# The feed-forward layer on the 1561 chosen rows, with the selection moved into the last graph layer and a threshold search over score bits

## The edit

The stages `norm` and `split_weights` ahead of the feed-forward layer are gone. In the third `sage` layer TensorE now transposes each finished tile into rows of 125 nodes, between the products of the next tile; VectorE normalises them, takes their score and writes a row of 513 numbers (normalised, normalised plus x, score) that goes to DRAM, while normalised plus x goes to the output. The feed-forward weights are loaded and split in this layer as well. The loops over tiles on TensorE, VectorE and the load queue are written out for this layer.

`ffn_chosen` replaces `ffn1`. It finds the 1561st score by eight rounds that each fix four bits of it (three in the first), each with a comparison of all scores with up to 15 candidates on VectorE and a sum over the partitions on TensorE. The chosen rows are numbered, GpSimd gathers them in 13 slots of 125 rows, and they are worked on in groups of 4, 4, 4 and 1 slots; the last slot holds 61 rows that count. GpSimd scatters the results of each slot to the output. The diff shows the new lines; `ffn1` is removed whole.

```diff
+DIGITS = [(28, 7)] + [(s, 15) for s in range(24, -1, -4)]
...
+        if tail:
+            rr, raw, junk = tail.rr, s.sb("raw", [B, 4]), s.sb("junk", [B, D])
...
+            row_turned, row_var, row_dev, row_ready, rown = (s.sem(n) for n in ("row_turned", "row_var", "row_dev", "row_ready", "row_steps"))
+            ends = [min(NB, T * (t + 1) // B) for t in range(NT)]
+            ROWS = [(e0, e1 - e0) for e0, e1 in zip([0] + ends, ends)]
...
+                def store_rows(t):
+                    j, n = ROWS[t]
+                    sp.wait_ge(row_ready, t + 1)
+                    for p in HALVES:
+                        for to, from_ in ((dram.rows2, rr[p, 0:n, :]), (tail.out, rr[p, 0:n, D:2 * D])):
+                            sp.dma_start(to[B * j:B * (j + n), :].rearrange("(i p) f -> p i f", p=B)[p], from_).then_inc(tail.stored[t % 2], 16)
...
+                    sp.dma_start(f1.rearrange("p (k m) -> p k m", k=KH), rows128(tail.i.w1)).then_inc(w_in, 16)
+                    sp.dma_start(f2.rearrange("p (k m) -> p k m", m=D), rows128(tail.i.w2)).then_inc(w_in, 16)
+                    for to, from_ in tail.small:
+                        sp.dma_start(to, from_).then_inc(small_in, 16)
+                for t in range(1, NT):
...
                     for g in range(SG):
                         sp.wait_ge(adj_used, SG * (t - 1) + g + 1)
                         load(t, g)
+                    if t >= 2:
+                        store_rows(t - 2)
+                store_rows(NT - 2)
+                store_rows(NT - 1)
...
+                def rows(t):
+                    j, n = ROWS[t]
+                    pe.wait_ge(own, DVE_N * (t + 1) + 1)
+                    if t:
+                        pe.wait_ge(row_ready, t)
+                    for i in range(n):
+                        for h in range(KH):
+                            ins = nc.tensor.transpose(bank(i)[:, half(h)], c.xT[:, h, B * (j + i):B * (j + i + 1)], c.ident[:])
+                    ins.then_inc(row_turned, 1)
...
                     for g in range(SG):
+                        if tail and g == 2 and t:
+                            rows(t - 1)
...
+                if tail:
+                    for t in range(NT):
+                        tile(t, t % 2)
+                    rows(NT - 1)
...
+                    act.wait_ge(w_in, 32)
+                    for f, W in ((f1, tail.w1), (f2, tail.w2)):
+                        nc.scalar.activation(W[0], f, ACT.Copy, scale=WS).then_inc(w_high, 1)
+                    for t in range(NT):
+                        n = ROWS[t][1]
+                        act.wait_ge(row_var, t + 1)
+                        nc.scalar.activation(dev[:, 0:n], mv[:, 0:n, 1], ACT.Sqrt, bias=c.eps5[0:B, 0:1]).then_inc(row_dev, 1)
...
+                def rows(t):
+                    j, n = ROWS[t]
+                    dve.wait_ge(row_turned, t + 1)
+                    if t:
+                        dve.wait_ge(tail.stored[(t - 1) % 2], 64 * ((t - 1) // 2 + 1))
+                    for i in range(n):
+                        ins = v.bn_stats(stats[:, i, :], bank(i))
+                    rstep(ins)
+                    for i in range(n):
+                        ins = v.bn_aggr(mv[:, i, :], stats[:, i, :])
+                    ins.then_inc(row_var, 1)
+                    dve.wait_ge(row_dev, t + 1)
+                    dve.wait_ge(row_var, t + 1)
+                    rstep(v.reciprocal(rs[:, 0:n], dev[:, 0:n]))
+                    for i in range(n):
+                        ins = v.tensor_scalar(rr[:, i, 0:D], bank(i), mv[:, i, 0:1], rs[:, i:i + 1], ALU.subtract, ALU.mult)
+                    rstep(ins)
+                    for i in range(n):
+                        v.tensor_tensor(rr[:, i, D:2 * D], rr[:, i, 0:D], bank(i), ALU.add)
+                    for i in range(n):
+                        ins = v.scalar_tensor_tensor(junk[:], rr[:, i, 0:D], 1.0, tail.wr[:], ALU.mult, ALU.mult, accum_out=raw[:, i:i + 1])
+                        rstep(ins)
+                    v.tensor_scalar(tail.score[:, j:j + n], raw[:, 0:n], tail.br[:, 0:1], None, ALU.add)
+                    v.tensor_scalar(rr[:, 0:n, 2 * D], raw[:, 0:n], tail.br[:, 0:1], None, ALU.add).then_inc(row_ready, 1)
...
+def ffn_chosen(nc, c, tail, dram, out):
...
+    SLOTS = -(-TOPK // B)
+    REST = TOPK - B * (SLOTS - 1)
+    GROUPS = [(k, min(4, SLOTS - k)) for k in range(0, SLOTS, 4)]
+    FAR = 4096.0
...
+                step(v.tensor_scalar(over[:, 0, :], tail.score[:], 0.0, None, ALU.is_ge))
+                v.tensor_reduce(part[:, 0:1], over[:, 0, :], AX.X, ALU.add).then_inc(parts, 1)
+                step(v.tensor_scalar(sgn[:], total(0)[:, 0:1], float(TOPK), None, ALU.is_ge))
+                v.tensor_scalar(want[:], sgn[:], float(2 * TOPK - N - 1), float(N - TOPK + 1), ALU.mult, ALU.add)
+                step(v.tensor_scalar(sgn[:], sgn[:], 2.0, 1.0, ALU.mult, ALU.subtract))
+                step(v.tensor_scalar(flip[:], tail.score[:], sgn[:, 0:1], None, ALU.mult))
+                for n, (shift, k) in enumerate(DIGITS):
+                    step(v.tensor_tensor(cand[:, 0:k], tail.digits[:, n, 0:k], pre[:].to_broadcast([B, k]), ALU.bitwise_or))
+                    step(v.tensor_tensor(over[:, 0:k, :], flip[:].unsqueeze(1).to_broadcast([B, k, NB]),
+                                         cand[:, 0:k].bitcast(F32).unsqueeze(2).to_broadcast([B, k, NB]), ALU.is_ge))
+                    v.tensor_reduce(part[:, 0:k], over[:, 0:k, :], AX.X, ALU.add).then_inc(parts, 1)
+                    step(v.tensor_scalar(junk[:, 0:k], total(n + 1)[:, 0:k], want[:, 0:1], None, ALU.is_ge, ALU.add, accum_out=digit[:]))
+                    step(v.tensor_scalar(more[:], digit[:], float(1 << shift), None, ALU.mult))
+                    step(v.tensor_tensor(pre[:], pre[:], more[:], ALU.bitwise_or))
+                step(v.tensor_tensor(cut[:], pre[:].bitcast(F32), sgn[:], ALU.mult))
+                v.tensor_scalar(mask[:, 0:NB], tail.score[:], cut[:, 0:1], None, ALU.is_gt)
+                v.tensor_scalar(mask[:, NB:2 * NB], tail.score[:], cut[:, 0:1], None, ALU.is_equal).then_inc(masks, 1)
+                dve.wait_ge(ranked, 1)
+                step(v.tensor_copy(pos[:], ps[3][0:B, 0:2 * NB]))
+                step(v.tensor_tensor_scan(off[:], pos[:], pos[:], 0.0, ALU.add, ALU.max))
+                step(v.tensor_tensor(off[:], off[:], pos[:], ALU.subtract))
+                step(v.tensor_tensor(pos[:], off[:], ps[2][0:B, 0:2 * NB], ALU.add))
+                step(v.scalar_tensor_tensor(pos[:], pos[:], FAR + 1.0, mask[:], ALU.subtract, ALU.mult))
+                step(v.scalar_tensor_tensor(lo[:], pos[:, 0:NB], FAR, pos[:, NB:2 * NB], ALU.add, ALU.add))
+                step(v.tensor_scalar(hi[:], lo[:], (B - 1) / 2.0, 1.0 / B, ALU.subtract, ALU.mult))
+                step(v.tensor_scalar(hi_r[:], hi[:], ROUND, None, ALU.add))
+                step(v.tensor_scalar(hi[:], hi_r[:], ROUND, None, ALU.subtract))
+                step(v.scalar_tensor_tensor(lo[:], hi[:], -float(B), lo[:], ALU.mult, ALU.add))
+                step(v.tensor_tensor(oh_hi[:], hi[:].unsqueeze(2).to_broadcast([B, NB, SLOTS]),
+                                     c.row[0:B, 0:SLOTS].unsqueeze(1).to_broadcast([B, NB, SLOTS]), ALU.is_equal))
+                v.tensor_scalar(who[:, :, 0, :], oh_hi[:], c.col[0:B, 0:1], None, ALU.mult)
+                step(v.tensor_tensor(who[:, :, 1, :], oh_hi[:], c.row[0:B, 0:NB].unsqueeze(2).to_broadcast([B, NB, SLOTS]), ALU.mult))
+                for j in range(0, NB, 5):
+                    v.tensor_tensor(oh_lo[:, j:j + 5, :], lo[:, j:j + 5].unsqueeze(2).to_broadcast([B, 5, B]),
+                                    c.row[0:B, 0:B].unsqueeze(1).to_broadcast([B, 5, B]), ALU.is_equal).then_inc(hot, 1)
+                dve.wait_ge(named, 1)
+                step(v.tensor_copy(node_j[:], ps[4][0:B, SLOTS:2 * SLOTS]))
+                step(v.scalar_tensor_tensor(node[:], node_j[:], float(B), ps[4][0:B, 0:SLOTS], ALU.mult, ALU.add))
+                v.tensor_copy(idx[:], node[:]).then_inc(idx_ready, 1)
...
+                def lows(g):
+                    dve.wait_ge(x_high, g + 1)
+                    for h in range(KH):
+                        ins = v.tensor_tensor(xl[:, h, at(g)], ps[6 + h][:, 0:wide(g)], xh[:, h, at(g)], ALU.subtract)
+                    ins.then_inc(x_low, 1)
+                def finish(k):
+                    dve.wait_ge(f2, k + 1)
+                    if k >= 2:
+                        dve.wait_ge(y_out, k - 1)
+                    v.scalar_tensor_tensor(y[:, k % 2, :], ps[4 + k % 2][0:B, 0:D], 1.0 / WS, tail.b2[:], ALU.mult, ALU.add).then_inc(evacuated, 1)
+                    dve.wait_ge(evacuated, k + 1)
+                    v.scalar_tensor_tensor(ob[:, k, :], y[:, k % 2, :], rows[:, k, 2 * D:2 * D + 1], rows[:, k, D:2 * D], ALU.mult, ALU.add).then_inc(y_out, 1)
+                lows(0)
+                for g, (first, n) in enumerate(GROUPS):
```

(176 more changed lines are left out.)

91 lines of the change are left out of this document (37 added, 54 removed).

## The program it belongs to

```python
# N = 3125, D = 256, H = 1024
x = x + _L1_gnn_ref(...) + _L1_mix_ref(...)
x = x + _L1_ffn_ref(_layernorm(x, axis=-1)[None], ...)[0]

def _L1_ffn_ref(x, attention_mask, wr, br, w1, b1, w2, b2):
    weights = (jnp.einsum('bsd,do->bso', x, wr) + br)[..., 0]
    k = max(1, int(CAPACITY * s))            # CAPACITY = 0.5
    kk = k - 1 if k > 1 else 1               # 1561
    _, idx = jax.lax.top_k(weights, k)
    sel_idx = idx[:, :kk]
    sel = jnp.take_along_axis(x, sel_idx[:, :, None], axis=1)
    h = jax.nn.gelu(jnp.einsum('bkd,dh->bkh', sel, w1) + b1)
    y = jnp.einsum('bkh,hd->bkd', h, w2) + b2
    y = y * jnp.take_along_axis(weights, sel_idx, axis=1)[..., None]
    processed = jnp.zeros_like(x).at[batch_idx, sel_idx].set(y)
    return processed + x
```

## Baseline

| | |
|---|---|
| time, median of 3 | 2247.16 us (2247.13 to 2251.39) |
| the profiled execution | 2252.55 us, its span 2250.8 us |
| TensorE busy | 1764.1 us (78%) |
| VectorE busy | 1300.4 us (58%) |
| GpSimd busy | 1116.5 us (50%) |
| ScalarE busy | 595.4 us (26%) |
| DMA, mean over the span | 102 GB/s |

### Its profile

How to read it: one execution, slowest core, us unless ns; L and a number is a source line. 1 busy time by engine, 2 the same in 40 slices (tenths; PEclk the granted TensorE clock), 3 DMA queues, 4 the chain that set the end, 5 groups by cost and what they waited for, 6 DMA issues and landing times. The chain is left out here.

```text
span 2250.8 us, 25718 instructions
## 1 busy us (share of the span) xinstructions
PE 1764.1 (78%) x8446; PEld 1034.2 (46%) x8446; DVE 1300.4 (58%) x2672; ACT 595.4 (26%) x940; POOL 1116.5 (50%) x888
## 2 busy tenths in 40 slices
PE   7984554544553869999999619799989999997996
PEld 6962222222222654555554418655565565544543
DVE  6878866776764457777777404645541231125996
ACT  4001111110110136666666211312120010003453
POOL 0768787887875868888888767000000000000344
PEclk9557787867775559999999757899999999997998
DMA  6347788878876212221210200344325433521002
GB/s 173 85 135 197 213 225 217 226 220 219 226 204 165 57 30 45 35 34 34 34 34 5 68 1 2 63 102 107 93 60 130 127 83 100 129 70 38 1 4 82
DMA packets 193284, 229.07 MB, mean 102 GB/s; under 512 B 66688, under 2 KB 174292, under 8 KB 187811
## 3 DMA queue, kind: packets, MB, share of 16 engines
q1 hardware_dynamic: 126001, 172.58, 29.1%
q0 software_dynamic: 67200, 55.46, 11.1%
HBM read 148.81 MB, written 78.24 MB: 101 GB/s over the span
## 5 line engine op out<-in xcount | busy, mean ns | idle before, releaser
L715 POOL DMA_INDIRECT adjacency<-all_cell_val,all_cell_idx x400 | 519.4, 1299 | 151.9 <-issue 120.9
L281 POOL DMA_INDIRECT edge_ring<-b_rows,all_src_idx x400 | 493.9, 1235 | 186.8 <-issue 169.4
L1755 POOL TENSOR_TENSOR ffn_hl<-ffn_hid,ffn_hh 128x448 f16<-128x448 f32 x56 | 70.2, 1256 | 742.6 <-ACT ffn_hid L1772 742.5
L1568 PE MATMUL bank<-sage_adj,sage_zh 125*128 125x448 f16 x1050 | 370.1, 352 | 3.4 <-DVE sage_zl L1622 3.4
L1568 PE MATMUL bank<-sage_adj,sage_zl 125*128 125x448 f16 x1050 | 370.0, 352 | 0.0
L535 DVE SCALAR_TENSOR_TENSOR edge_ring<-edge_ring,w_keep 125x256 f32<-125x256 f32 x399 | 192.9, 483 | 128.8 <-DMA edge_ring<-b_rows,all_src_idx 109.0
L1214 ACT ACTIVATE bank<-bank,w_shift,w_scale 128x448 f32<-128x448 f32 x224 | 147.1, 697 | 76.7 <-PE bank L728 69.8
L1645 DVE TENSOR_TENSOR sage_u<-bank,w_rd 128x448 f32<-128x448 f32 x42 | 26.2, 624 | 236.2 <-PE bank L1573 233.4
L1568 PEld LDWEIGHTS bank<-sage_adj,sage_zh 125*128 125x128 f16 x1050 | 102.6, 98 | 101.8 <-issue 8.0
L1568 PEld LDWEIGHTS bank<-sage_adj,sage_zl 125*128 125x128 f16 x1050 | 102.7, 98 | 99.7 <-issue 5.8
L690 DVE SCALAR_TENSOR_TENSOR edge_junk<-bank,all_key_c,all_later 125x400 f16<-125x400 f32 x232 | 145.4, 627 | 0.0
(11 more groups left out here) (435 smaller groups left out, 3474.9 us busy)
## 6 DMA issues: line engine op xcount, KB each, us to landing
sage_adj<-adjacency SPq DMA_DIRECT2D x105, 490.0 KB
run_max<-edge_ring SPq DMA_DIRECT2D x40, 1120.0 KB
adjacency<-edge_zero SPq DMA_DIRECT2D x25, 714.0 KB
experts_gb<-gate_rows SPq DMA_DIRECT2D x56, 224.0 KB
edge_ring<-b_rows,all_src_idx POOLq DMA_INDIRECT x400
adjacency<-all_cell_val,all_cell_idx POOLq DMA_INDIRECT x400
sage_adj<-adjacency SPq DMA_DIRECT2D x105, 56.9 KB
run_max<-edge_ring SPq DMA_DIRECT2D x40, 130.0 KB
```

The lines of the kernel that those rows point to most:

```text
L281: nc.gpsimd.indirect_dma_start(ring[:, k % RING, :], None, dram.rows[:, :], bass.IndirectOffsetOnAxis(ap=c.src_idx[:, k:k + 1], axis=0)).t ...
L715: nc.gpsimd.indirect_dma_start(dram.adj_flat, bass.IndirectOffsetOnAxis(ap=c.cell_idx[:, k:k + 1], axis=0), c.cell_val[:, k:k + 1], None). ...
L1568: ins = mm(ps[4 * b + h][:, 0:T], z[:, g * JG + j, half(h)], adj[g][:, j, :], start=(g == 0 and j == 0 and z is zh), stop=False)
L1755: nc.gpsimd.tensor_tensor(hl[:, m, :], hid[:, m, :], hh[:, m, :], ALU.subtract).then_inc(low, 1)
```

## A guess before measuring

After a serial tail, TensorE was taken to bound the feed-forward layer. The new tail of 8 + 15 + 28 + 14 + 21 + 71 + 8 = 165 us replaces 228, 63 us less: 2184 us, between 2165 and 2207.

## Measured

Faster: a run takes 2.9% less time than it did.

| | before | after |
|---|---|---|
| time, median | 2247.14 us (2247.12 to 2251.39) | 2183.45 us (2179.99 to 2185.69) |
| ratio of the times | 1 | 0.9711 (95% interval 0.9691 to 0.973) |
| the profiled execution, its span | 2252.55 us, 2250.8 us | 2185.69 us, 2183.8 us |

The stages ahead of the third graph layer are the same in both kernels, but they end at different times in the traces of this case, between 1837.58 and 1842.17 us. These are its rows in the timelines of VectorE, before and after.

What follows compares the result with a forecast made beforehand.

Steps and rivals of the forecast that it cites:

- The way to 2250 us: Strongest opposing case: dependent selection steps at 5.5 us a round, row stores starving graph-layer loads by 6 us a tile.
- transposes inside the graph layer: In the third graph layer, 42 added transposes on TensorE at the matmul's pitch, 8 us.
- rows of the last tile: After the third graph layer's last tile, short VectorE operations for its rows, about 12 us.
- from there to the search: Between the last tile's rows and the search, a barrier of 3 us.
- search: Before the gathers, nine rounds of about 3.1 us, each with VectorE passes and a TensorE round trip, 28 us.
- numbering and one-hot products: Between search and gathers, numbering the chosen rows with one-hot products, 14 us.
- first gathers, their transposes and splits: Ahead of the products, the first group waits 8 us for gathers; transposes and splits at a low clock take 8 us.
- low halves held back by GpSimd's gathers: In the feed-forward layer, GpSimd, busy 22 us with 13 gathers, delays the low halves by some 5 us.
- products: Feed-forward matmuls on TensorE with halved columns, three groups and the small one, some 71 us.
- from the last product to the end: After the products, the last slot, its scatter and the end, 8 us.
- The products before: Feed-forward layer of the kernel before: its 672 matmuls of 448 columns need 128 us.
- the 57 us that were to go: TensorE time in the feed-forward layer that halving the columns was to remove, 57 us.

## Looking back

### Why the prediction was right

The forecast was 2184 us between 2165 and 2207, and the kernel took 2183.45, 63.7 us less than before.

**The main cause is the halved columns.** The products of the feed-forward layer, from the first to the last, took 136.7 us before and 77.0 after. With the same new kernel and all 3125 rows chosen the time was 2249.98 us, 1.0017 of the kernel before (1.0008 to 1.0027): without the choosing the rest of the change, as it is built here, gains nothing. It is not that its parts do nothing: with all rows the end, where the 50 output stores went, was 15.5 us shorter than before, but the products were 11.3 us longer, and TensorE waited 10.3 us at the starts of its groups there. From a fixed instruction at the start of the third graph layer to the end, that kernel took 70.5 us more than the changed one for 12 slots more, and a kernel with four slots fewer 26.3 us less. A slot of 125 rows is worth about 6 us.

**Hiding the row work is worth 48 us, and the search and the gathers take as much.** With the rows of all seven tiles transposed, normalised, scored and stored after the layer instead of inside it, the kernel took 2228.27 us, and 48.1 us more from that fixed instruction to the end. The weight split stayed in the layer there, so what hiding it is worth is not shown. What came in the place of the old preparation between the layer and the first product is the search of 22.8 us, the numbering of 10.6 and the gathers with their transposes of 15.8, 49.2 us together. So the stretch from the end of the layer to the first product is 65.2 us, where it was 64.1 with normalising, weight split and scores. With six of eight search rounds left out the kernel took 2165.29 us and the gathers began 16.12 us earlier: the rounds stand on the path one by one. The way to 2250 us that the prediction named, rounds of 5.5 us and row stores that starve the layer's loads by 6 us a tile, did not come: a round takes 2.69 us, and the layer as a whole grew by 3.0.

**The terms of the sum.** The prediction named these, and the trace of the changed kernel has:

| term | predicted | measured, us |
|---|---|---|
| transposes inside the graph layer | 8 | 3.0 (the layer's growth against the kernel before; with the rows taken out it is 4.7 shorter) |
| rows of the last tile | 12 | 9.6 |
| from there to the search | 3 | 6.4 |
| search | 28 | 22.8 |
| numbering and one-hot products | 14 | 10.6 |
| first gathers, their transposes and splits | 16 | 15.8 |
| low halves held back by GpSimd's gathers | 5 | 0.2, within the products |
| products | 71 | 77.0 |
| from the last product to the end | 8 | 12.6 |
| sum | 165 | 157.8 |

- *Search, numbering, rows.* A round was taken at 3.1 us and takes 2.69 (the sum ahead of the rounds, which counts the scores of zero or more, and the first round are shorter); its short operations start 0.2 us apart. These three terms, all chains of short VectorE operations, were set 11 us too high together.
- *First gathers: right in the sum, by luck.* The prediction had 8 us for four gathers, by the time that GpSimd spends on each, and 8 us for transposes and splits. TensorE got the fourth gather 11.4 us after the index was written, since a gather lands some 5.9 us after its issue, and transposes and splits took 4.4.
- *Low halves of the hidden values held back by 5 us: this step failed.* GpSimd makes them behind its gathers, and the second product needs them. Its 13 gathers end at 2098.9 us, but the first product ran partly at the lower clock and its matmuls lasted to about 2109.6; the eighth low half was done at about 2109.7, and the second product began at 2109.74, some 0.2 us late. The first product hid the delay.
- *Products: mis-sized by 6 us.* The pitch (the time from the start of one matmul to the next), taken from the kernel before and scaled with the columns, was right: at the full clock matmuls of 500 columns start 0.211 us apart and those of 256 columns 0.109. The Trainium skill, "TensorE: Matmul & The Clock Gate", section "Wait — 56ns, not 53.3ns?", has columns over 2.4 GHz plus 2.5 ns, 0.211 and 0.109 us by estimate, and the trace agrees. At these pitches the 504 matmuls (144 of 500 columns, 312 of 256, and 48 of 125 that start 0.055 us apart) come to about 67 us by estimate, so the 71 of the prediction had 4 us to spare. What the sum had not makes 8.7 us: gaps of 2.2 and 1.4 us at two ends of groups, since VectorE made the low halves of the next group's x only after the last result of this one; about 1.6 us at each of the two places where some eight matmuls ran 0.42 us apart at the lower clock, after the long idle stretch and after the first gap; and 1.9 us for the transposes of later groups. Some 1 us is not accounted for. With these low halves made earlier both gaps went, the clock stayed at 1.00 at those places, and the kernel took 2174.51 us, 5.8 us less from the fixed instruction to the end. The products before were set too low as well, 128 us against 136.7, so the 57 us that were to go came out near the 59.7 that went.
- *To the search: 6.4 us, not 3.* The 3 us stood for a barrier alone. After the last tile SyncE still issues four stores of rows, from 2038.70 to 2043.14 us, while no other engine works, and the barrier of all engines lets VectorE go 1.9 us behind them:

```profile
2038.70 0.31 SPq L1528 DMA_DIRECT2D x_rows<-w_qT  x1
2039.05 0.49 SPq L1528 DMA_DIRECT2D out_x<-w_qT  x1
2039.59 1.73 SPq L1528 DMA_DIRECT2D x_rows<-w_qT  x1
2041.35 1.79 SPq L1528 DMA_DIRECT2D out_x<-w_qT  x1
2045.05 0.06 DVE L1806 MEMSET ffn_pre<- 125x1 int32 x1 [6.38 <-PEq L85]
```

- *The end: 12.6 us, not 8.* The last product ends at 2171.2 us, but GpSimd issues its last scatter (the DMA that writes a slot's results to their rows of the output) only at 2173.5: the four of the third group wait behind the low halves of the last one, and five scatters go out 1.5 us apart from 2167.5 on. 8.6 us then pass between the end of that last instruction and the end of the span. No run moved the scatters, so how much of this they cost is not shown.

**Why the total was so near: partly luck.** Terms that were too high by 21 us and terms that were too low by 14 leave the sum 7 us too high, 165 against 157.8: over the part of the kernel that changed, the saving was 69.8 us, not 63. The medians differ by only 63.7 for two reasons outside that part. The unchanged stages ended 2.8 us later in the trace of the changed kernel (1842.17 against 1839.37 us), and the profiled execution lay 5.4 us above its median before and 2.2 after. In the traces of the changed kernel's variants the unchanged stages ended between 1837.58 and 1840.75 us; whether they are in fact longer in the new kernel is open. So the mechanism was right, halved columns against a serial selection, but that 2184 was met within 1 us is luck.

### What to carry to other kernels

When work is cut to the chosen part, count what choosing costs on the path: here 49 us of search, numbering and gathers stood against 60 us of products, and with the normalising and scoring, 48 us, not hidden under matmuls that ran anyway, 19 of the 64 us gained would have been left. Price a chain of short dependent operations by the start-to-start distance of such operations in the trace, times their number, and a gather that is waited for by its landing, not by its instruction (here 5.9 against 1.21 us). Where one engine serves two groups in program order, look at each group's end for the other's input that it makes too late.

### What the runs showed of the hardware that was not expected

- A gather issued by GpSimd, in a row of 13, is slow to land: one of 125 rows of 2052 bytes took 5.6 to 6.2 us from issue to landing (median 5.9), while its instruction took 1.21 us. Others were in flight beside it. The Trainium skill, "DMA: Bandwidth & Descriptors", section "Anatomy of one DMA — SWDGE (gpsimd) path", fits 2.0 us plus the bytes over 436 GB/s to a DMA from GpSimd, 2.6 us by estimate for these 256.5 KB; the trace differs, and it decides.
- In the changed kernel a gap of 2.2 us in TensorE's work was followed, 1 us after it had begun again, by 3 us at the lower clock; a gap of 1.4 us later was not. In the kernel with all rows chosen the first gap of 2.2 us was followed by the lower clock as well, and three later gaps of the same 2.2 us were not. So the length of the gap alone does not decide it, and what does is open. These are stretches of that kernel, behind its first and its second gap; the clock is the third column from the right.

```profile
2128.00:2130.00 2.00, 2.00 (x6) 0.75 (x5) 0.00 (x0) 0.88 (x2) 1.70 (x2) 0.50 0.63 141
2154.00:2156.00 2.00, 2.00 (x16) 1.50 (x14) 0.00 (x0) 1.98 (x4) 1.70 (x2) 1.00 0.62 141
```

- Issuing a store from SyncE took 0.31 us for the first and 1.79 us for the fourth of the same set.
- Turning a group's eight blocks of 125 x 128 f32 on TensorE took 1.90 us at the lower clock, ahead of the first product, and 1.02 us at the full one, beside the first group's products. Inside the graph layer, at the full clock, eight blocks were passed in 0.87 us, 0.109 us each.
